# Attention block on eight cores: how the last two V banks are emptied, how unit 2 is ended, where one low part stands, and how many warm-up products there are

**Trace summary.** The page is one execution under the profiler, slowest core; times in us unless marked ns, Lnnn a source line. Parts: engine busy times, 40 slices in busy tenths (PEclk is TensorE's granted clock), DMA queues, the critical chain, the costliest instruction groups (busy, mean ns, idle before and its releaser), DMA issues.

```text
span 274.8 us, 5184 instructions; the slowest of 8 cores (273.7 to 274.8 us)
## 1 busy us (share of the span) xinstructions
PE 268.3 (98%) x2004; PEld 223.4 (81%) x2004; DVE 235.5 (86%) x423; ACT 146.8 (53%) x262; POOL 16.5 (6%) x16
## 2 busy tenths in 40 slices
PE   8799999999999999999999999999999999999995
PEld 7688889999778888888888888888888878888884
DVE  2575999687999988899999989999998997999942
ACT  3576684774257654542955543395565356556300
POOL 0000591000040000000000100000010000000000
PEclk9999999999999999999999999999999999999999
DMA  6989600000029400000025630001564000030022
GB/s 131 286 283 335 227 0 4 1 2 0 2 38 190 80 2 1 2 0 0 2 101 198 113 53 0 2 0 46 204 139 75 4 0 1 2 153 0 0 79 76
DMA packets 7274, 19.47 MB, mean 71 GB/s; under 512 B 849, under 2 KB 1873, under 8 KB 6354
## 3 DMA queue, kind: packets, MB, share of 16 engines
q1 hardware_dynamic: 5138, 14.95, 16.4%
q0 software_dynamic: 2112, 4.19, 9.0%
HBM read 10.75 MB, written 4.19 MB: 54 GB/s over the span
## 4 chain that ended last, share of the span: by engine, by line
PE 92%; DVE 3%; DMA 3%; ACT 1%; SPq 1%; issue 0%; DVEq 0%
PE o_ps L952 55%; PE o_ps L1044 6%; PE o_ps L1049 6%; PE o_ps L1045 6%; PE s_ps L952 5%; PE kq_ps L952 5%; DMA ring<-in_wo_dram 3%; PE o_ps L911 2%; PE o_ps L912 2%; PE o_ps L913 2%; DVE v_lo L631 1%; PE kq_ps L913 1%; PE kq_ps L912 1%; PE kq_ps L911 1%; DVE key_max L646 1%; PE o_ps L1082 0%
## 5 line engine op out<-in xcount | busy, mean ns | idle before, releaser
L952 PE MATMUL o_ps<-v_hi,prob_hi 64*128 64x512 f32 x248 | 48.4, 387 | 0.4 <-DVE v_lo L631 0.4
L952 PE MATMUL o_ps<-v_hi,prob_lo 64*128 64x512 f32 x248 | 48.3, 386 | 0.0
L952 PE MATMUL o_ps<-v_lo,prob_hi 64*128 64x512 f32 x248 | 48.3, 386 | 0.0
L646 DVE TENSOR_TENSOR key_max<-ring,key_max 128x512 f32<-128x512 f32 x56 | 38.5, 688 | 8.8 <-ACT ring L477 7.6
L485 ACT ACTIVATE prob_hi<-prob 128x512 fp32r<-128x512 f32 x36 | 22.9, 637 | 36.2 <-DVE prob L700 22.6
L952 PEld LDWEIGHTS o_ps<-v_hi,prob_hi 64*128 64x128 f32 x248 | 23.2, 184 | 5.9 <-DVE v_lo L631 0.9
L952 PEld LDWEIGHTS o_ps<-v_hi,prob_lo 64*128 64x128 f32 x248 | 23.2, 184 | 4.9
L952 PEld LDWEIGHTS o_ps<-v_lo,prob_hi 64*128 64x128 f32 x248 | 23.3, 184 | 4.8
L486 ACT ACTIVATE prob<-prob 128x512 f32<-128x512 f32 x43 | 26.7, 621 | 0.0
L707 DVE TENSOR_TENSOR prob_lo<-prob,prob_hi 128x512 fp32r<-128x512 f32 x36 | 24.6, 682 | 1.7 <-ACT prob L486 1.7
L721 DVE TENSOR_TENSOR key_sum<-key_sum,prob 128x512 f32<-128x512 f32 x37 | 25.3, 684 | 0.0
(11 more groups left out here) (208 smaller groups left out, 602.1 us busy)
## 6 DMA issues: line engine op xcount, KB each, us to landing
xnat<-in_x_dram SPq DMA_DIRECT2D x4, 1024.0 KB, 10.3
xnat<-bias_row POOLq DMA_DIRECT2D x4, 1024.0 KB, 8.2
ring<-in_xT_dram SPq DMA_DIRECT2D x6, 512.0 KB, 10.8
out_dram<-xnat SPq DMA_DIRECT2D x3, 1024.0 KB, 3.9
ring<-in_wo_dram SPq DMA_DIRECT2D x4, 256.0 KB, 7.1
ring<-in_wvT_dram SPq DMA_DIRECT2D x3, 256.0 KB, 7.0
out_dram<-xnat SPq DMA_DIRECT2D x3, 256.0 KB, 2.6
xt_in<-in_xT_dram SPq DMA_DIRECT2D x2, 256.0 KB, 9.5
```

Source lines behind the costliest of these rows:

```text
L646: nc.vector.tensor_tensor(key_max[:, :], place(u, t), before, ALU.max).then_inc(s_key_max, 1)
L952: return nc.tensor.matmul(ps, stat[rows, :], mov[rows, :], start=first, stop=last)
```

**Starting point.**

| what | before |
|---|---|
| median of 3 runs | 277.0 us |
| the profiled execution's own time | 276.62 us |
| its span on the slowest core | 274.8 us |
| spans of the 8 cores | 273.7 to 274.8 us |
| PE (TensorE matmul) busy | 268.3 us, 98% |
| DVE (VectorE) busy | 235.5 us, 86% |
| ACT (ScalarE) busy | 146.8 us, 53% |
| POOL (GpSimd) busy | 16.5 us, 6% |
| PE's share of the chain that ended last | 92% |

**Reference program.**

```
q = x @ wq + bq            # 2048 x 64
k = x @ wk + bk            # 2048 x 64
v = x @ wv + bv            # 2048 x 512
attn = softmax(q @ k.T)    # 2048 x 2048, over the keys
out = (attn @ v) @ wo + bo + x
```

**Patch.** Seven things are altered. (1) V's tiles 14 and 15 are copied raw from their banks by ScalarE (`v_take`, into `neg_rows[1]` and `blocks`), and split into high and low part later, from these copies: the high parts at m = 2, the low ones at m = 3 and 4 of unit 0. (2) Unit 0's first weighing step then waits for the low parts of tiles 12 and 13, and its second one for both raw copies; its step for m = 14 waits for the low parts of tiles 14 and 15. (3) VectorE's `v_low(10)` stands ahead of `spread_max(FIRST)` and `less_max(0)`, `v_low(11)` ahead of `turn_rows` of the bias. (4) `s_between` is signalled by the last product of side 12's second job rather than by a score product behind it. (5) Unit 2's last two key tiles are weighed in halves as the others are, not tile by tile with `end_tile`, so its banks end in pairs, 0 and 2 first, and then 1 and 3. (6) `take_raw`, `finish_raw` and unit 3's first high products take the banks in the order 0, 2, 1, 3 (`TAKEN`). (7) There are 20 warm-up products rather than 15.

```diff
--- before.py
+++ after.py
@@ -60,11 +60,11 @@
     HELD = 6
     APART = 10
     SPLIT = 13
-    CLOSED = 14
+    TAKEN = (0, 2, 1, 3)
     LATE = NT - TPU
     SUMS = NT - 1
     HEAD = D // 2
-    WARM = 15
+    WARM = 20
     assert 2 * R == P and NU * CH == N and KT * P == D and D == CH and P // BK == TPU and 2 * XC == CH
     assert (NT, NX, KT, TPX) == (16, 8, 4, 2)
 
@@ -230,6 +230,7 @@
         s_v_ps = sem("s_v_ps")
         s_v_hi = sem("s_v_hi")
         s_v_lo = sem("s_v_lo")
+        s_v_raw = sem("s_v_raw")
 
         s_s_ps = sem("s_s_ps")
         s_kept = sem("s_kept")
@@ -284,6 +285,13 @@
 
             return n - tiles(LAST) - HELD
 
+        def v_raw(t):
+
+            return neg_rows[1] if t == NT - 2 else blocks[:, :, :].rearrange("p f i -> p (f i)")
+
+        def v_from(t):
+            return v_bank(t)[:, :] if t < NT - 2 else v_raw(t)
+
         def hi_of(n):
             return prob_hi[n % DEPTH] if held(n) < 0 else last_parts[2 * held(n)]
 
@@ -304,16 +312,14 @@
 
         def ended(u, j):
 
-            if u < LAST - 1:
-                return 2 * u + j % 2 + 1
-            return 2 * (LAST - 1) + (u - LAST + 1) * TPU + j + 1
+            return 2 * u + (j % 2 if u < LAST else j) + 1
 
         def kept_back(u):
 
             return 0 if u == LAST - 1 else FINISHED
 
         def frees(u):
-            return KT + TPU + min(u, LAST - 1) * FINISHED
+            return KT + TPU // 2 + min(u, LAST - 1) * FINISHED
 
         def rests(u):
             return u * (TPU - FINISHED) + (FINISHED if u == LAST else 0)
@@ -323,7 +329,7 @@
             u, m = n // NT, n % NT
             if u == LAST:
                 return s_weighed, m + 1
-            if m < (NT - 1 if u < LAST - 1 else CLOSED):
+            if m < NT - 1:
                 return s_steps, steps(u, m, TPU)
             return s_o_ps, ended(u, TPU - 1)
 
@@ -460,8 +466,15 @@
                                          bias=bkq[R:P, :]).then_inc(s_kq_hi, 1)
 
             def v_high(t):
-                act.wait_ge(s_v_ps, t + 1 if t < NT - 2 else NT)
-                nc.scalar.copy(v_hi[:, t, :], v_bank(t)[:, :]).then_inc(s_v_hi, 1)
+                if t < NT - 2:
+                    act.wait_ge(s_v_ps, t + 1)
+                else:
+                    act.wait_ge(s_v_raw, t - NT + 3)
+                nc.scalar.copy(v_hi[:, t, :], v_from(t)).then_inc(s_v_hi, 1)
+
+            def v_take(t):
+                act.wait_ge(s_v_ps, NT)
+                nc.scalar.copy(v_raw(t), v_bank(t)[:, :]).then_inc(s_v_raw, 1)
 
             def keep_scores(u, k, t):
 
@@ -555,8 +568,9 @@
             exps(0)
             v_high(13)
             exps(1)
-            v_high(14)
-            v_high(15)
+            act.wait_ge(s_bias, 1)
+            v_take(14)
+            v_take(15)
 
 
             for u in range(NU):
@@ -567,7 +581,7 @@
                         for j in range(FINISHED, TPU):
                             scale_rest(u, j)
                     if m == NT - 1 and u == LAST - 1:
-                        for j in range(TPU):
+                        for j in TAKEN:
                             take_raw(j)
                     if ahead < NU * NT and m > 0:
                         exps(ahead)
@@ -576,6 +590,9 @@
                             keep_scores(u + 1, ORDER_P2.index(t), t)
                     if m == 0:
                         exps(ahead)
+                    if u == FIRST and m == 2:
+                        v_high(14)
+                        v_high(15)
 
         @block.vector
         def _(dve):
@@ -628,8 +645,8 @@
             def v_low(t):
 
                 dve.wait_ge(s_v_hi, t + 1)
-                ins = nc.vector.tensor_tensor(v_lo[:, t, :], v_bank(t)[:, :], read(v_hi[:, t, :]), ALU.subtract)
-                if t < NT - TPU:
+                ins = nc.vector.tensor_tensor(v_lo[:, t, :], v_from(t), read(v_hi[:, t, :]), ALU.subtract)
+                if t < NT - TPU or t >= NT - 2:
                     ins.then_inc(s_v_lo, 1)
                 else:
                     ins.then_inc(s_o_free, 1)
@@ -783,7 +800,7 @@
                 if j == 0:
                     dve.wait_ge(s_xbias[LAST - 1], 16)
                     dve.wait_ge(s_inv, LAST * (P // BK))
-                dve.wait_ge(s_scaled, rests(LAST - 1) + j + 1)
+                dve.wait_ge(s_scaled, rests(LAST - 1) + TAKEN.index(j) + 1)
                 tile = unit_tile(LAST - 1, j)
                 nc.vector.scalar_tensor_tensor(out=tile, in0=scaled(LAST - 1, j), scalar=inv_sum[:, j:j + 1], in1=tile,
                                                op0=ALU.mult, op1=ALU.add).then_inc(s_joined, 1)
@@ -843,12 +860,12 @@
             v_low(9)
             join_max(FIRST)
             dve.wait_ge(s_bias_part, 2 * KT)
+            v_low(10)
             spread_max(FIRST)
             less_max(0)
-            v_low(10)
             q_low(3)
+            v_low(11)
             turn_rows(bias_part[:, :], (s_bias_part, 2 * KT))
-            v_low(11)
             part_rows(BIAS, ALU.add, False)
             less_max(1)
             join_rows(BIAS, ALU.add)
@@ -859,8 +876,6 @@
             v_low(13)
             prob_low(1)
             add_keys(1)
-            v_low(14)
-            v_low(15)
 
 
             for u in range(NU):
@@ -898,8 +913,10 @@
                     if 0 < u < LAST and m == 1:
                         for j in range(FINISHED, TPU):
                             join_rest(u - 1, j)
+                    if u == FIRST and m in (3, 4):
+                        v_low(NT - 5 + m)
                     if u == LAST and 0 < m <= TPU:
-                        finish_raw(m - 1)
+                        finish_raw(TAKEN[m - 1])
                     if u < LAST and m == BLOCKS_AT:
                         block_max(u + 1)
                         part_max(u + 1)
@@ -965,9 +982,7 @@
                     kq_ready(LAST)
                 even, odd = [(score_bank(u, k + i)[:, :], k_hl[:, (t + i) * P:(t + i + 1) * P]) for i in range(2)]
                 half(*even, q_hh[:, unit_cols(u)], 0, first=True)
-                mm = half(*odd, q_hh[:, unit_cols(u)], 1, first=True)
-                if (u, k) == (FIRST + 1, 0):
-                    mm.then_inc(s_between, 1)
+                half(*odd, q_hh[:, unit_cols(u)], 1, first=True)
                 half(*even, q_ll[:, unit_cols(u)], 0)
                 half(*odd, q_ll[:, unit_cols(u)], 1).then_inc(s_pairs, 1)
 
@@ -1018,14 +1033,22 @@
                     mm.then_inc(s_kq_ps if job >= NT else s_v_ps, 1)
                 elif h == 1 and k == 0 and n == 0:
                     mm.then_inc(s_sides, 1)
+                elif i == BETWEEN and h == 1 and k == KT - 1 and n == 2:
+                    mm.then_inc(s_between, 1)
 
             def weigh_step(u, m, i):
 
                 hi, lo = hi_of(tiles(u) + m), lo_of(tiles(u) + m)
+                if u == FIRST and i == 0 and m == NT - 2:
+                    pe.wait_ge(s_v_lo, NT - 2)
                 if m == 0 and i < 2:
-                    pe.wait_ge(s_o_free, KT + 2 * (i + 1) if u == 0 else frees(u - 1) + i + 1)
                     if u > 0:
+                        pe.wait_ge(s_o_free, frees(u - 1) + i + 1)
                         pe.wait_ge(s_scaled, rests(u - 1) + i + 1)
+                    elif i == 0:
+                        pe.wait_ge(s_o_free, frees(0))
+                    else:
+                        pe.wait_ge(s_v_raw, 2)
                 else:
                     pe.wait_ge(s_steps, steps(u, m, i) - 1)
                 if i == 0:
@@ -1118,7 +1141,7 @@
                     score_pair(FIRST + 1, 0, ORDER_P2[0])
 
             for u in range(LAST):
-                for m in range(NT if u < LAST - 1 else CLOSED):
+                for m in range(NT):
                     pairs = [(ORDER_P2.index(t), t) for t in SCORES_P2[m][::2]]
                     for k, t in pairs:
                         if (u, k) != (FIRST, 0):
@@ -1131,15 +1154,11 @@
                     for i in range(1, TPU):
                         weigh_step(u, m, i)
 
-            pe.wait_ge(s_steps, steps(LAST - 1, CLOSED, 0))
-            for j in range(TPU):
-                end_tile(LAST - 1, CLOSED, j, o_ps[j], slice(0, D))
-
             for m in range(APART):
                 pe.wait_ge(s_prob_hi, tiles(LAST) + m + 1)
-                for j in range(TPU):
+                for i, j in enumerate(TAKEN):
                     if m == 0:
-                        pe.wait_ge(s_scaled, rests(LAST - 1) + j + 1)
+                        pe.wait_ge(s_scaled, rests(LAST - 1) + i + 1)
                     weigh_high(LAST, m, j, o_ps[j], slice(0, D), m == 0)
                 pe.wait_ge(s_prob_lo, tiles(LAST) + m + 1)
                 for j in range(TPU):
```

**Predicted.** TensorE, busy for 98% of the span, was taken to bound the kernel almost everywhere. Two waits gone (-0.85 us) and a loss at unit 2's end (+0.25 us) gave -0.6 us, so 276.4 us, range 275.7 to 277.2 us.

**After the run.** New time over old: 0.9946, so faster.

| | before | after |
|---|---|---|
| median time | 277.02 us | 275.47 us |
| ratio after to before | | 0.9946 (95% interval 0.9931 to 0.996) |
| mean span of a core, all executions / the profiled one | 274.2 us (profiled) | 273.06 us (all) |
| stretch from the first k/q product to PE's last product, mean of the 8 cores in the profiled execution | 253.47 us | 252.34 us |

What follows compares the result with a forecast made beforehand.

Steps and rivals of the forecast that it cites:

- Tile 15's wait: PE's 0.44 us wait for tile 15's low part goes, as ScalarE copies free the banks about one VectorE subtraction earlier.
- work put off to m = 3 and 4 of unit 0: Splitting of tiles 14 and 15 put off to m = 2 to 4 of unit 0 falls on engines with room.
- Tile 10's wait: PE's 0.41 us wait for tile 10's low part goes, since v_low(10) comes ahead of the spreading of the maxima.
- The warm-up: At the start, five further products last at most 1.2 us; PE idles 1.45 us a little later; counted as zero.
- The loss at unit 2's end: Banks end later and four ScalarE copies follow one another; PE idles about 0.45 us, net loss about 0.25 us.

**Why the prediction was wrong.**

The forecast was 0.6 us less (276.4 us); 1.55 us were measured (277.02 to 275.47 us). The direction was right, the sizes of its terms were not. "Stretch" is the time from PE's first k/q product to its last product; "row" is the idle time that the timeline prints in brackets.

**The main cause** is that the raw copies take VectorE off the path into unit 0. With V's tiles 14 and 15 split from their banks again and all else of the change kept, the kernel took 276.68 us, 1.0008 of the kernel before (0.9986 to 1.0031), and PE's stretch was 253.74 us against 252.34 us: 1.40 us, more than the whole gain of 1.13 us within that stretch. The rest of the change without the copies lost 0.27 us.

**Tile 15's wait, forecast to give 0.44 us, was the step that failed: a mis-sized term, 1.40 us in the changed kernel.** I read the idle time of the row as the price. First, a wait costs from start to start: 0.61 us, and 0.11 us more at the product behind it, 0.72 us for a row of 0.44. Second, the row only told the distance between PE and VectorE. VectorE's list runs to the end of tile 15's low part, 64.05 us into the stretch before and 64.30 us with the copies undone, with at most 0.16 us of waiting just ahead of that end before and none with the copies undone; what PE saves ahead of it beyond that lengthens this wait, which grew to a row of 1.11 us. The forecast had the banks free about one VectorE subtraction (0.6 us) earlier. They come free 1.27 us earlier: the copies on ScalarE end at 79.49 + 0.59 = 80.08 us, 62.78 us into the stretch, just before PE wants the banks at 80.30 us. VectorE catches up later: its work put off to m = 3 and 4 of unit 0 caused no pitch over 0.3 us between PE's products there, as forecast.

**Tile 10's wait, forecast to give 0.41 us on its own, failed in kind.** The wait did go, but VectorE then stood 0.41 us waiting for that tile's high part, and PE waited a row of 0.18 us for tile 11. From start to start PE lost 0.66 us at tile 10 before (starts 0.78 and 0.34 us apart rather than twice 0.227) and loses 0.45 us at tile 11 after (0.57 and 0.34). PE reaches unit 0 0.56 us earlier in the stretch, with the raw copies or without; without them it loses all of that again, and 0.24 us more, by unit 0's second step. The two terms could not be added; the first is worth something only once the second has been taken. What the order of VectorE's list is worth by itself, with the copies in place, was not tested.

**The signal s_between, not counted at all,** showed no idle row, but pitches of 0.44 and 0.34 us between PE's products; put back alone it made the stretch 0.14 us longer (252.48 against 252.34 us).

**The warm-up, counted as zero, stays open.** Inside the stretch it changes nothing: with 15 products again the changed kernel had 252.33 us. Its time was 275.54 us beside 275.02 us; the ratios to the kernel before were 0.9968 and 0.9945, with intervals that overlap. Other kernels timed beside these two speak against a gain of that size. The mean span less the stretch was 20.40 us in the kernel before and 20.61 us in that one, both with 15 products, and 20.37, 20.40 and 20.52 us in three kernels with 20 (the changed one, the one with the copies undone, and the one with unit 2's last two tiles whole). For the time of the slowest core less the stretch it is 22.98 and 23.21 us with 15, and 22.69, 22.94 and 22.79 us with 20 (medians of 4 to 21 executions). So on the mean core the five products gave nothing clear of the scatter between kernels, and on the slowest of eight perhaps some tenths; zero was not shown wrong. My reason for it was too thin, as I read one core, where PE idled 1.45 us later on and could absorb the products. On a core whose first weights came at 5.50 us, PE ran dry for 0.73 us after 15 products, its first eight real products took 0.45 us each rather than 0.23 us, and no slack was left. The granted clock in the rows is 1.00 there; the pace of 0.45 us is near half of the later 0.23 us, as the lower of TensorE's two levels (1.2 and 2.4 GHz) would make it. The Trainium skill, "TensorE: Matmul & The Clock Gate", Part 1, says that the clock starts at the lower level and that activity releases it; the trace agrees, 0.45 us a product first and 0.23 us later, with PE at work in between. Such cores were few, and 20 products have a price on others: on 11 of 32 cores with 20 products no slack was left either, and on 4 of 24 with 15.

**The loss at unit 2's end, forecast as 0.25 us, did not come.** With its last two tiles weighed whole again the stretch was 252.29 us against 252.34 us. The four copies were taken as up to 0.59 us each, their length in the row, but follow one another every 0.49 us, close to the 0.46 us that PE spends on a bank, and the wait for the first hides behind the switch from halves to whole products (0.49 us after, 0.45 us before).

In sum, PE's stretch gave 1.13 us where the forecast had 0.6 us: 1.40 us by the copies, less the 0.27 us that the rest loses without them. The other 0.42 us of the 1.55 us lie outside the stretch, and no run shows what they are; the interval of the measured ratio leaves from nothing to 0.8 us for them.

**What to carry to other kernels.**

When PE waits for an engine whose own list has no gap, the row is a distance between two lists, not a price: find where the busy list ends, and take work out of it; shortening PE's side only lengthens the wait. Here 0.56 us saved ahead of such a wait was worth nothing until the wait itself was gone. Read costs of waits from start to start of the products, since idle rows leave out a part of each wait and all of the short ones. For a program whose time is the slowest of several cores, read the start on all of them before calling a change there free, and in more than one execution before calling it a gain: one pair of kernels showed 0.5 us here that the others did not bear out.

**What the runs showed of the hardware.**

- A wait of PE costs about 0.11 us beyond itself: the product behind it is followed after 0.34 us rather than 0.227 us, in each of the places read (behind rows of 0.41, 0.44, 0.18 and 1.11 us).
- With the raw copies undone, cores whose granted clock was 0.81 from 20 to 160 us showed a row of 0.19 us ahead of unit 0's second step, where cores at a clock of 1.00 showed 1.11 us. VectorE itself stood 0.32 us there for tile 14's high part (core 0): with a slower PE, VectorE's list has a gap, and the distance between the two lists is shorter.
- Copies from PSUM on ScalarE, 0.59 us long in their rows, started 0.49 us apart when they stood next to each other.
